# The front of a routed expert kernel: one-hot tables with paired elements, the prefix sum as one scan, three row buffers, and the first natural x loaded between the transposed x

**Profile.** One profiled execution on the slowest core, in us unless ns is written; L12 is line 12 of the kernel. 1 busy time (PEld: TensorE's weight loads), 2 busy tenths in 40 slices (PEclk: granted clock), 3 DMA queues, 4 the chain that ended last, 5 costly groups with the idle time before them and its releaser, 6 DMA issues.

```text
span 515.4 us, 13077 instructions
## 1 busy us (share of the span) xinstructions
PE 445.6 (86%) x3707; PEld 370.6 (72%) x3708; DVE 368.7 (72%) x629; ACT 144.7 (28%) x349; POOL 299.6 (58%) x275
## 2 busy tenths in 40 slices
PE   5897468777767777999999999999999999999980
PEld 2333237666556666889888898888898888988870
DVE  1399947999999997677656676666776666766560
ACT  1466202222022202333223332223332223322220
POOL 2165653688678868566554565645665545654552
PEclk9998859899789979999999999999999999999996
DMA  8999319956565652323332233332233322332232
GB/s 253 360 285 317 125 31 338 318 134 168 139 173 138 165 138 31 52 43 51 50 58 45 41 51 51 51 53 41 42 51 51 55 49 41 51 54 43 42 53 31
DMA packets 37087, 54.96 MB, mean 107 GB/s; under 512 B 4368, under 2 KB 30480, under 8 KB 36944
## 3 DMA queue, kind: packets, MB, share of 16 engines
q0 software_dynamic: 13632, 19.19, 23.1%
q1 hardware_dynamic: 23440, 35.59, 21.2%
HBM read 36.54 MB, written 18.23 MB: 106 GB/s over the span
## 4 chain that ended last, share of the span: by engine, by line
PE 58%; DVE 18%; issue 10%; POOL 6%; DMA 4%; DVEq 1%; SPq 0%; ACT 0%; POOLq 0%; ACTq 0%
PE bank L865 9%; PE bank L867 9%; PE bank L866 9%; PE bank L882 9%; PE bank L883 8%; PE bank L884 8%; DVE w_hi L658 3%; POOL w_lo L246 3%; DVE w_hi L586 2%; PE bank L850 2%; PE bank L784 2%; POOL x_rows L402 2%; DVE h_area L719 2%; DVE h_area L716 2%; DMA out<-y_out,scatter_at 2%
## 5 line engine op out<-in xcount | busy, mean ns | idle before, releaser
L527 ACT ACTIVATE act_h<-bank,b_sb 128x256 f32<-128x256 f32 x280 | 117.4, 470 | 320.3 <-PE bank L867 320.3
L442 POOL DMA_INDIRECT out<-y_out,scatter_at x70 | 123.6, 1766 | 107.7 <-DVE y_out L735 95.3
L882 PE MATMUL bank<-w_hi,h_area 128*128 x560 | 156.3, 279 | 27.6 <-DVE h_area L719 27.6
L883 PE MATMUL bank<-w_lo,h_area 128*128 x560 | 156.2, 279 | 0.0
L865 PE MATMUL bank<-x_hi,w_hi 128*128 128x256 f16 x560 | 152.8, 273 | 3.8 <-DVE x_lo L700 3.5
L884 PE MATMUL bank<-w_hi,h_area 128*128 x560 | 156.0, 279 | 0.0
L866 PE MATMUL bank<-x_lo,w_hi 128*128 128x256 bf16 x560 | 152.7, 273 | 0.0
L867 PE MATMUL bank<-x_hi,w_lo 128*128 128x256 f16 x560 | 152.7, 273 | 0.0
L402 POOL DMA_INDIRECT x_rows<-rows_dram,gather_at x74 | 75.9, 1026 | 42.6 <-POOL gather_at L395 30.5
L719 DVE TENSOR_TENSOR h_area<-act_h,h_area 128x512 bf16<-128x512 f32 x140 | 97.0, 693 | 4.8
L716 DVE TENSOR_SCALAR h_area<-act_h 128x512 f16<-128x512 f32 x140 | 65.1, 465 | 41.3 <-ACT act_h L527 32.6
(11 more groups left out here) (114 smaller groups left out, 333.0 us busy)
## 6 DMA issues: line engine op xcount, KB each, us to landing
stage<-in_w SPq DMA_DIRECT2D x32, 512.0 KB, 6.0
rows_dram<-h_area SPq DMA_DIRECT2D x16, 264.0 KB, 3.0
w_hi<-in_x_t SPq DMA_DIRECT2D x8, 512.0 KB, 7.6
w_lo<-in_x SPq DMA_DIRECT2D x8, 512.0 KB, 9.1
out<-w_lo SPq DMA_DIRECT2D x16, 256.0 KB, 5.6
x_rows<-rows_dram,gather_at POOLq DMA_INDIRECT x74
out<-y_out,scatter_at POOLq DMA_INDIRECT x70, 4.0
b_sb<-in_b SPq DMA_DIRECT2D x1, 1024.0 KB, 9.9
```

Of the source, the lines that this page charges most:

```text
L442: pool.indirect_dma_start(out=out, out_offset=numbers(scatter_at[:, s, m:m + 1]), in_=y_out[:, s, m, :], in_offset=None, compute_op=ALU.ad ...
L527: nc.scalar.activation(act_h[:, j, part], ps_h[j][:, part], ACT.Gelu_apprx_tanh, bias=b1_sb[:, bass.ds(e * FC + f, 1)]).then_inc(gelu_done, 1)
L882: mm(ps_y[m], h_hi[:, f, rows], w_hi[:, at], start=(f == 0), stop=False)
L883: mm(ps_y[m], h_hi[:, f, rows], w_lo[:, at], start=False, stop=False)
```

**Old kernel.**

- time, median of 3 runs (lowest, highest): 519.34 us (517.11, 519.39)
- span of the profiled execution: 515.4 us
- TensorE matmul busy: 445.6 us, 86%
- TensorE weight load busy: 370.6 us, 72%
- VectorE busy: 368.7 us, 72%
- ScalarE busy: 144.7 us, 28%
- GpSimd busy: 299.6 us, 58%
- DMA moved: 54.96 MB, mean 107 GB/s

**Reference program.**

```python
def cond(Efou, y, weight):                      # (16,256,256), (16,256), (1,256,256,1)
    w = weight[:, :, :, 0] * y[:, None, :] / sqrt(256)
    w = w * rsqrt(sum(w * w, axis=2, keepdims=True) + 1e-08)
    return einsum('boi,bil->bol', w, Efou.reshape(b, in_f, img_size)).reshape(b, img_size, out_f)

def ffn(x, gate_w, w1, b1, w2, b2):             # 8 experts, top 2, D=256, F=1024
    probs = softmax(einsum('bsd,ed->bse', x, gate_w), axis=-1)
    topk_probs, topk_idx = top_k(probs, 2)
    oh = one_hot(topk_idx, 8)
    h = gelu(einsum('bsd,fed,bske->bskf', x, w1, oh) + take(b1, topk_idx, axis=0))
    y = einsum('bskf,def,bske->bskd', h, w2, oh) + take(b2, topk_idx, axis=0)
    return sum(y * topk_probs[..., None], axis=-2)

out = x + ffn(cond(x, cond_1024, weight), gate_w, w1, b1, w2, b2)      # x (16,256,256) float32
```

**Patch.**

- Tables: one-hot elements of two neighbouring tokens lie side by side (`l=2` innermost), the comparison reads `col2`, in which every number stands twice, and VectorE also multiplies the token table by the payload, which GpSimd did. TensorE reads the tables at a step of 2.
- Routing: tensors lie expert-major (`[P, E, Q]`), the choice works on the raw logits, the marks are 16-bit, the prefix over a partition's own tokens is one scan of the choices, and the two prefix matmuls take its last column (8 columns instead of 256). The slots of both choices come from one multiply and one reduce.
- Loads: natural x of the first group is loaded between the second and third group of transposed x. TensorE conditions pair 0 between the two halves of the gate matmuls, and pair 1 around the second turn.
- Rows are stored through three buffers, the third lying in `x_rows`; the gates of pairs 0 and 1 are written after later rows.
- Expert 0 is split by VectorE alone: two pieces after the tables and `expert_of`, two after `rows_of`. The first gathers read `rows_of` directly.
- All stores of x into the output come behind the first gather (one of eight pairs stood ahead of it).

```diff
@@ -75,7 +75,7 @@
         J = TOP * Q
         def hots(start, n):
-            return w_hi[:, HOTS + J * start:HOTS + J * (start + n)].rearrange("p (j n) -> p j n", n=n)
+            return w_hi[:, HOTS + J * start:HOTS + J * (start + n)].rearrange("p (j n l) -> p j n l", n=n, l=2)
         tokens_hot, lo_hot = hots(0, U), hots(U, P)
         stage = sb("stage", [P, PIECES, WC // PIECES], F32)
...
-        rows_out = h_area[:, :].rearrange("p (k c j n) -> p k c j n", k=2, c=IC, j=2)
+        rows_two = h_area[:, :].rearrange("p (k c j n) -> p k c j n", k=2, c=IC, j=2)
+        rows_out = [rows_two[:, 0, :, :, :], rows_two[:, 1, :, :, :], x_rows[:, :, :, :]]
         cw = sb("cw", [P, IC, S], F32)
...
@@ -273,15 +276,19 @@
                     sp.dma_start(stage[:, k * n + i, :],
                                  src[:, i * width:(i + 1) * width]).then_inc(w_in[k * n + i], 16)
-            for g in range(NG):
+            def load_xt(g):
                 for c in range(DC):
                     sp.dma_start(xt_sb[:, c, samples(g), :], x_t[samples(g), c * P:(c + 1) * P, :].rearrange(
                         "b p i -> p b i")).then_inc(xt_in[g], 16)
             for g in range(NG // 2):
+                load_xt(g)
+            load_x(0)
+            for g in range(NG // 2, NG):
+                load_xt(g)
+            for g in range(1, NG):
                 load_x(g)
             load_w(0, 0)
-            for g in range(NG // 2, NG):
-                load_x(g)
             rows = rows_dram[0:T, :].rearrange("(b c p) l -> c p b l", b=B, c=IC)
             out_rows = out[0:T, :].rearrange("(b c p) l -> c p b l", b=B, c=IC)
@@ -295,13 +302,11 @@
                 sp.wait_ge(gates_out, n + 1)
                 for c in range(IC):
                     sp.dma_start(rows[c][:, 2 * n:2 * n + 2, :],
-                                 rows_out[:, n % 2, c, :, :]).then_inc(rows_stored[n % 2], 16)
...
+                                 rows_out[n % 3][:, c, :, :]).then_inc(rows_stored[n % 3], 16)
+                if n == 2:
                     load_w(0, 1)
-                if n == 2:
+                if n == 3:
                     sp.wait_ge(consts_ready, 1)
                     for m in range(SUB):
@@ -309,13 +314,12 @@
                         sp.dma_start(rows_dram[pad, :], zero_row).then_inc(pad_stored, 16)
                         sp.dma_start(out[pad, :], zero_row[:, 0:D]).then_inc(pad_stored, 16)
                     sp.dma_start(b1_sb[:, :], b1).then_inc(b1_in, 16)
-                if n == 3:
-                    load_w(1, 0)
-
+            load_w(1, 0)
             sp.wait_ge(gathered[0], 16 * SUB)
             load_w(1, 1)
             sp.dma_start(b2_sb[:, :], b2.partition_broadcast(P)).then_inc(b2_in, 16)
-            for n in range(1, PAIRS):
+            for n in range(PAIRS):
                 init_out(n)
             for e in range(2, E):
                 load_w(e, 0)
...
@@ -376,19 +380,8 @@
                                               ALU.mult, ALU.mult)
                 last.then_inc(pool_xs, 1)
-            for n in range(4):
+            for n in range(POOL_PAIRS):
                 scale_pair(n)
-            rest_of(pool, pool, 0, 0)
...
             def pick_rows(to, t, s):
...
                 for m in range(SUB):
                     pool.indirect_dma_start(
                         out=x_rows[:, s, m, :], out_offset=None, in_=rows_dram,
-                        in_offset=numbers(gather_at[:, s, m:m + 1])).then_inc(gathered[s], 16)
+                        in_offset=numbers(at[:, m:m + 1])).then_inc(gathered[s], 16)
             def carry_wait():
                 pool.sem_inc(pool_passed, 1)
-            pool.wait_ge(tables_ready, 1)
+            for k in range(3):
+                pool.wait_ge(rows_stored[k], 16 * IC * len(range(k, PAIRS, 3)))
+            pool.wait_ge(pad_stored, 64)
+            pool.wait_ge(rows_ready, 1)
...
@@ -465,9 +455,11 @@
         def _(act):
             act.wait_ge(norm_ready, 1)
             nc.scalar.activation(root[:, :, :], norm[:, :, :], ACT.Sqrt).then_inc(root_ready, 1)
-            for h in range(2):
+            def take_gt(h):
                 act.wait_ge(gt_done, h + 1)
                 nc.scalar.copy(gt_sb[:, h, :], ps_gt[h][:, :]).then_inc(gt_taken, 1)
+            take_gt(0)
             act.wait_ge(small_in, 48)
...
-            g_v = g_all[:, :, :].rearrange("p (c b) e -> p c b e", c=IC)
+            g_v = g_all[:, :, :].rearrange("p e (c b) -> p c b e", c=IC)
+            def gates_of(n):
+                act.wait_ge(gates_ready, 1)
+                nc.scalar.copy(rows_out[n % 3][:, :, :, D:ROW],
+                               g_v[:, :, 2 * n:2 * n + 2, :]).then_inc(gates_out, 1)
             for n in range(PAIRS):
-                k = n % 2
-                pair = slice(2 * n, 2 * n + 2)
                 if n + 2 < PAIRS:
                     scale_pair(n + 2)
                 act.wait_ge(cond_done, n + 1)
-                if n >= 2:
-                    act.wait_ge(rows_stored[k], 16 * IC * (n // 2))
+                if n >= 3:
+                    act.wait_ge(rows_stored[n % 3], 16 * IC * (n // 3))
                 for c in range(IC):
                     for j in range(2):
                         b = 2 * n + j
-                        last = nc.scalar.activation(rows_out[:, k, c, j, 0:D],
-                                                    ps_cond[k][c][:, j * D:(j + 1) * D],
+                        last = nc.scalar.activation(rows_out[n % 3][:, c, j, 0:D],
+                                                    ps_cond[n % 2][c][:, j * D:(j + 1) * D],
                                                     ACT.Copy, scale=dn[:, c, b:b + 1])
                 last.then_inc(cond_out, 1)
-                if n == 0:
-                    act.wait_ge(gates_ready, 1)
-                nc.scalar.copy(rows_out[:, k, :, :, D:ROW], g_v[:, :, pair, :]).then_inc(gates_out, 1)
+                if n in (1, 2):
+                    gates_of(n - 1)
+                if n >= 2:
+                    gates_of(n)
             act.wait_ge(b1_in, 16)
             act.wait_ge(tables_ready, 1)
...
+                return ap.rearrange("p e q -> p q e")
             dve.wait_ge(small_in, 48)
...
@@ -586,90 +588,82 @@
                 v.tensor_scalar(piece(w_hi, e, i), stage[:, i, :], F16_MAX, -F16_MAX,
                                 ALU.min, ALU.max).then_inc(head_done[i], 1)
+            dve.wait_ge(consts_ready, 1)
             dve.wait_ge(logits_done, 1)
+            raw = ps_log.rearrange("p e c b -> p e (c b)")
             dn_q = dn[:, :, :].rearrange("p c b -> p (c b)")
-            dve.wait_ge(consts_ready, 1)
...
+            def choose(k, scores):
+                step(v.tensor_reduce(top[:, :], by_token(scores), AX.X, ALU.max))
+                if k == 0:
+                    v.tensor_tensor(tmp[:, :, :], scores, over_e(top[:, :]), ALU.subtract)
+                step(v.tensor_tensor(mark[:, :, :], scores, over_e(top[:, :]), ALU.is_equal))
+                if k == 0:
+                    v.tensor_tensor(tmp[:, :, :], tmp[:, :, :], over_e(dn_q),
+                                    ALU.mult).then_inc(shifted_ready, 1)
+                step(v.tensor_tensor(mark[:, :, :], mark[:, :, :], rev[:, :, :], ALU.mult))
+                step(v.tensor_reduce(pick[:, :], by_token(mark[:, :, :]), AX.X, ALU.max))
+                step(v.tensor_tensor(chosen[:, k, :, :], over_e(pick[:, :]), rev[:, :, :], ALU.is_equal))
+            choose(0, raw)
+            step(v.scalar_tensor_tensor(left[:, :, :], chosen[:, 0, :, :], VERY_LOW, raw,
                                         ALU.mult, ALU.add))
-            step(v.tensor_reduce(top[:, :], logits[:, :, :], AX.X, ALU.max))
...
+            choose(1, left[:, :, :])
+            step(v.tensor_tensor(both[:, :, :], chosen[:, 0, :, :], chosen[:, 1, :, :], ALU.add))
+            v.tensor_tensor_scan(upto[:, :, :].rearrange("p e q -> p (e q)"),
+                                 not_first[:, :, :].rearrange("p e q -> p (e q)"),
+                                 both[:, :, :].rearrange("p e q -> p (e q)"), 0.0,
+                                 ALU.mult, ALU.add).then_inc(upto_ready, 1)
             dve.wait_ge(exp_ready, 1)
-            step(v.tensor_reduce(total[:, :], probs[:, :, :], AX.X, ALU.add))
+            v.tensor_tensor(tmp[:, :, :], both[:, :, :], probs[:, :, :], ALU.mult)
+            step(v.tensor_reduce(total[:, :], by_token(probs[:, :, :]), AX.X, ALU.add))
             step(v.reciprocal(total[:, :], total[:, :]))
-            step(v.tensor_tensor(tmp[:, :, :], first[:, :, :], second[:, :, :], ALU.add))
-            step(v.tensor_tensor(tmp[:, :, :], tmp[:, :, :], probs[:, :, :], ALU.mult))
             v.tensor_tensor(g_all[:, :, :], tmp[:, :, :], over_e(total[:, :]),
                             ALU.mult).then_inc(gates_ready, 1)
-            head_of(0, 0)
-            head_of(0, 1)
             dve.wait_ge(prefix_done, 1)
```

(143 more changed lines are left out.)

96 lines of the change are left out of this document (20 added, 76 removed).

**Predicted.** The prediction took one VectorE chain in the front to bound the start of TensorE's tile work. Savings of 1 + 12.7 + 1.3 = 15 us, less 1.5 given back, took 519.3 to 505.8 us, range 500 to 513.

**After the run.** New time over old: 0.9895, so faster.

The changed kernel took 513.04 us (median of 4 runs, 511.81 to 513.54) against 518.72 us before: ratio 0.9895, 95% interval 0.9873 to 0.9918, so 5.7 us faster. The profiled execution has a span of 510.1 us, 5.3 us less than before. VectorE's busy time fell from 368.7 to 353.1 us and GpSimd's from 299.6 to 277.9 us.

The account below looks back on a forecast made before the run.

Parts of the forecast that it names:

- The pairing doubles VectorE's rate, and the tables take 9.8 us: Tables on VectorE: paired innermost elements at half the token time, 9.8 us instead of 22.5, 12.7 us saved.
- The reading of the old place tables: Place tables before the change: 8.5 us each, 4.5 at the token rate, the rest GpSimd's payload multiply beside them.
- The logits come 6 us later: Start of the VectorE chain: conditioning of two pairs ahead on TensorE delays the logits from 22.3 us by 6 us.
- Routing takes 12.5 us: Routing on VectorE up to part_h: 12.5 us instead of 19.8, so part_h ends near 41, one microsecond earlier.
- The whole front is one chain through VectorE: Front, logits to first gathers: ending this chain earlier shortens the whole span; 15 us gained at the gathers.
- a shorter tail: From the last table to the first gather: about 6.3 us instead of 7.6, one pick gone, 1.3 us saved.
- 1.5 us are given back behind the gathers: Behind the gathers: first output pair stored there and two weight pieces split beside them cost 1.5 us.
- The strongest way to the other side: Tables: pairing brings no rate, place tables stay at 8.5 us, gathers 3 us late, kernel 522 us; slower had chance 0.04.
- at the plain rate without that contention, 516 us: Tables: passes at the plain, unpaired rate without GpSimd's contention; kernel 516 us, no chance of its own given.

**Why the prediction was right in its direction and too large in its size.**

The main cause of the measured outcome: the paired tables took the routing chain off the first gathers, and the conditioning of the rows, which the change did not make end earlier (56.2 us before, 56.6 after), became what releases them. With the conditioning made to end at 53.4 us (freed of its waits: on ScalarE ahead of the Exp, on TensorE pair 3 ahead of the prefix matmuls), the first gather started 3.7 us earlier and the kernel took 509.57 us instead of 513.04; with the conditioning made to end at 54.6 us by another order of the front, the gather started 2.6 us earlier and it took 508.58 us. Inside the changed kernel the pairing is worth 7.8 us: with the tables unpaired and the rest of the change kept, the kernel took 520.84 us. That other order is the one of before, but for the first weight pieces, which are loaded behind natural x; so natural x loaded in between and conditioning begun early cost 4.5 us. The 7.8 and the 4.5 us do not add up to the 5.7 us gained, since they act on two chains of which only the later one counts, and the rest of the change (the new routing, the multiply and the weight pieces on VectorE) was not undone by itself in any run.

- *The pairing doubles VectorE's rate, and the tables take 9.8 us.* Right. The six passes took 10.1 us; a pass over 2,496 elements went from 2.76 us unpaired to 1.46 us, one over 4,096 from 4.42 to 2.28. By the Trainium skill, "VectorE: DVE Perf Modes", section "What auto-detection actually checks", VectorE takes its doubled mode for a two-input operation when every tensor is 16-bit with a step of one element; these numbers agree. The reading of the old place tables (the ones over 4,096 elements) holds too: of their 8.5 us each it put 4.5 down to the plain rate and the rest to GpSimd's multiply beside them, and unpaired without that multiply they took 4.42 us.
- *The logits come 6 us later.* Right: 5.5 us (22.3 to 27.8).
- *Routing takes 12.5 us, so part_h (the slot numbers from which the tables are made) ends near 41.* It ended at 44.3. Its operations were sized about right (13.3 us); the step left out the 3.24 us that VectorE stood still for the prefix matmuls. They lay in TensorE's queue behind pair 2, and pair 2 waited 6.1 us for ScalarE, which waited for the Exp's input. With the conditioning put ahead of the Exp on ScalarE the prefix matmuls came at 34.5 instead of 39.1 us.
- *The whole front is one chain through VectorE, so 15 us at its end are 15 us at the gathers.* This is the step that failed. `rows_of` was written at 60.2 us, but the gathers started at 63.3, released by the landing of the last stored rows: 8.9 us gained instead of 15. Term by term the 6.1 us that lack are 3.3 of the later part_h, 0.3 of the tables, 3.1 of the wait for the store, less 0.6 of a shorter tail. But a VectorE chain as fast as predicted would have gained hardly more, and two runs show it. With that same order on ScalarE, part_h ended at 40.3 us and the tables at 50.8, just as predicted; with the order of loading and conditioning undone, the tables ended at 45.8 us. `rows_of` was still written only at 60.0 and 58.2 us, and the gathers started at 62.5 and 60.7 us. Two waits tie them to the conditioning (56.6 and 54.6 us in these runs): the store of the last rows, and TensorE's queue, where the product of the tables stands behind the last conditioned pair, so that VectorE stood idle for 3.4 and 6.6 us. The trace of the kernel before had the number at hand: its conditioning ended at 56.2 us, hidden behind the tables. In five more kernels with paired tables, which changed only the order of the front or the warm-up, the gather again came 5.9 to 6.4 us behind the end of the conditioning, so that with an end at 56 us no gather could start much ahead of 62, however fast the tables became.
- *1.5 us are given back behind the gathers, for the output pair and two weight pieces.* Wrong in kind and size: 3.6 us were lost (8.9 gained at the gathers, 5.3 in the span). Neither named term shows: the first scatter follows its data by 0.9 us as before, and the weight pieces end at 63.9 us, well ahead of the first x at 69.3. Most of it, 2.5 us, goes with TensorE's clock. The 17 warm-up matmuls had ended as the rows arrived; now they end 5.2 us before. The granted clock is 0.50 (the lower level) from 71 to 75 us, where it was 1.00 before at the same stage; the first turn takes 1.11 instead of 0.60 us, and the first 18 products stand 0.21 instead of 0.11 us apart. The first turn also starts 0.3 us later behind the gather, and 0.7 us go between the first and the tenth tile, not traced further. With 41 instead of 17 warm-up matmuls the changed kernel took 510.89 us, 2.2 us less, but that interval overlaps at the edge, and its trace took back only 0.4 us between gather and first tile. Where the conditioning was freed of its waits, the longer warm-up took back 2.4 us there, and the time moved from 509.57 to 505.92 us.
- *The strongest way to the other side: pairing brings no rate and the place tables stay at 8.5 us, 522 us; at the plain rate without that contention, 516 us.* Neither occurred. (The sum for 522 leaves out the 1.5 us given back, which the 516 has.) The run with unpaired tables is the second of the two, its six passes taking 19.6 us and each place table 4.42; it took 520.84 us, 4.8 us more than the 516, and that this is near the 522 is luck. Its part_h ended at 44.9 instead of 41 us, so its gather started 1.0 us ahead of the 72.2 us before, not 5; and behind the gathers its span lost 4.9 us, 3.2 of them before the first tile's sum, where the clock had fallen as above.

The measured 513.04 us lies just above the upper end of the range, 513. With the conditioning freed of its waits and the warm-up lengthened, the kernel took 505.92 us, where the prediction had put the change.

What stays open: a later tile can lose 1.7 us again by a lower granted clock, as with the freed conditioning (0.65 between 190 and 194 us) and with unpaired tables (0.68 between 201 and 205 us). These are single profiled executions. No run here separates why the same wait costs the clock in one kernel and not in another, so how much of the freed conditioning's 3.7 us at the gathers is kept by itself is not settled: with only the conditioning put ahead of the Exp the kernel took 509.89 us, against 509.57. Nor is it settled why that kernel's median is 3.2 us under the changed kernel's when its gather came 0.8 us earlier and its profiled span is 1.9 us shorter.

**What to carry to other kernels.**

Before a long chain is shortened, list every semaphore that its last consumer waits for and read when each of the others fires: the second latest caps the gain, and here it stood some 6 us behind the end of a queue that the change made no shorter. Do the same for the inputs of that chain: `rows_of` is written by VectorE, but the product that it is made from stood behind the same conditioning in TensorE's queue. An in-order engine that serves two chains (here ScalarE, with the Exp of the gates ahead of the scaling) passes the delay of one on to the other, so work that is ready is put ahead of a wait. And a warm-up sized for the old arrival of data has to be sized again when data arrive earlier or later.

**What the runs showed of the hardware.**

- A GpSimd multiply by a scalar over 2 x 256 fp32 columns takes 0.94 us alone, and 4.66 and 5.54 us beside VectorE's two-input 16-bit passes, while those passes lost at most 0.2 us (2,496 elements in 1.62 instead of 1.46 us). It can go the other way: in the kernel before, passes of 4,096 elements took 8.58 us beside a GpSimd multiply over two 16-bit inputs, and 4.42 us without it. The Trainium skill, "SBUF — State Buffer", section "SBUF: two separate sides", has the two engines take a shared port pair in turns, for a whole instruction, where VectorE's operation has two SBUF inputs and GpSimd's reads SBUF; instructions stretched on either side agree with it.
- Matmuls whose two operands are read at a step of two 16-bit elements cost nothing more: 64 of them took 2.58 us at the full clock in the changed kernel, 32 at step one took 1.34 us in the kernel before.
- With 41 warm-up matmuls alone, TensorE idled only 1.7 us between the first turn and its products, and the products, after seven at full pace, still ran at the lower level from 70.5 to 73.7 us (granted clock 0.50). With the conditioning freed as well, and in the kernel before, the products behind the same gap of 1.7 us stayed at a step of 0.11 us. A warm-up up to the data does not assure the higher level.
